# Second attention with late normalisation and shared score work, a loader that reads whole records, and all shared down products ahead of the strips

### What does this kernel compute?

```python
# L1 attention: q, k = elu(.) + 1, per head of 16 columns, running sums over positions
s = s + jnp.einsum('bhd,bhm->bhdm', k_i, v_i)
z = z + k_i
qs = jnp.einsum('bhd,bhdm->bhm', q_i, s)
qz = jnp.einsum('bhd,bhd->bh', q_i, z)[..., None]
values = qs / (qz + 1e-06)                     # then values @ Wo + bo, added to h
# L1 ffn
shared_out = silu(x @ sgw) * (x @ suw) @ sdw    # all tokens, inner width 512
topk_ids, topk_val = argmax(x @ gate_w), max(x @ gate_w)
xs = x * sigmoid(topk_val)[:, None]
order = argsort(topk_ids); sorted_x = xs[order]
d = grouped(silu(grouped(sorted_x, gw)) * grouped(sorted_x, uw), dw)   # one expert per token
out = shared_out + d[argsort(order)]            # added to h
```

### What does the change do?

1. Attention: q is no longer divided before the scores. The transposed inverse denominator is copied out of PSUM by ScalarE (`spread_evac`), and VectorE multiplies the attention's output by it while it takes that out of PSUM (`val_norm`, in place of ScalarE's `val_evac`). Two of the four score banks are preset by TensorE with 0 or -3e38 (identity times mask, bf16) and taken out by ScalarE with a Relu; VectorE masks the other two. Even and odd heads are added up in the same PSUM columns, so the output has 208 columns and not 416, and the output product two chunks and not four. The output bias is added to h in the stage before (`h2_bias`). The pipeline's lags are shorter (12 steps and not 14 on TensorE, 10 and not 12 on VectorE).
2. Loader: the three entries of a feed lie together and are read in one call, before the wait for the lane. The windows are read back by SyncE's queue: the first one between the first two feeds, the others behind the second feed.
3. All eight shared down products stand ahead of the first strips.

```diff
@@ sync
-            def feed(n, lane):
-                ...
-                e = sp.value_load(entry(n + T_EXPERT), min_val=0, max_val=EXPERTS - 1)
-                at = sp.value_load(entry(n + T_SLOT), min_val=0, max_val=(SLOTS - 1) * SLOT)
-                free = sp.value_load(entry(n + T_FREE), min_val=1, max_val=MAX_QUADS + 1)
+            def entry(n):
+                row = table[0:1, FEED * n:FEED * (n + 1)] if isinstance(n, int) else table[0:1, bass.ds(n * FEED, FEED)]
+                _, (e, at, free) = nc.values_load_multi_w_load_instructions(row, engines=[sp.engine], min_val=0, max_val=(SLOTS - 1) * SLOT)
...
+            def feed(of, lane):
+                e, at, free = of
                 sp.wait_ge(s["copied_dve"], free)
                 sp.wait_ge(s["copied_act"], free)
                 sp.dma_start(feeds_s[:, bass.ds(at, SLOT)], experts1[bass.ds(e, 1)]...).then_inc(lane_in[lane], 16)
 
-            for n in range(2):
-                feed(n, n)
+            def window(i):
+                q, end = (WINDOW_PARTS + (STILL,))[i:i + 2]
+                sp.dma_start(xw[:, q:end, :], sorted_x[q * 128:end * 128, :]...).then_inc(windows_in[i], 16)
+
+            feed(entry(0), 0)
+            second = entry(1)
+            sp.wait_ge(xs_sent, 16 * GROUPS)
+            window(0)
+            feed(second, 1)
+            for i in range(1, len(WINDOW_PARTS)):
+                window(i)
             feeds = sp.value_load(table[0:1, T_FEEDS:T_FEEDS + 1], min_val=1, max_val=FEEDS)
             with sp.Fori(0, feeds) as r:
                 for j in range(2):
+                    of = entry(r * 2 + (j + 2))
                     sp.wait_ge(lane_in[j], 16 * (r + (SLOTS // 2 + 1)))
                     nc.sync.nop().then_inc(s["loaded"], 1)
-                    feed(r * 2 + (j + 2), j)
+                    feed(of, j)
@@ tensor
             def scores(g):
+                if g >= 1:
+                    pe.wait_ge(s["sc_ready"], 2 * g)
+                    pe.wait_ge(s["relu_ready"], 2 * g)
+                for r in range(2, 4):
+                    mm(bank(r, 4, GT)[0:GT, :, :], eye_b, never.unsqueeze(1).to_broadcast([GT, 4, GT]), start=True, stop=False)
+                pe.wait_ge(s["q1_ready"], g + 1)
                 pe.wait_ge(s["k1_ready"], 2 * (g + 1))
-                pe.wait_ge(s["qn_ready"], g + 1)
-                if g >= 1:
-                    pe.wait_ge(s["sc_ready"], 4 * g)
...
             def av(g):
-                for b in range(4):
-                    for r in range(4):
-                        head = 8 * (b // 2) + 2 * r + b % 2
-                        sc = S[0:GT, g % 2, (r * 4 + b) * GT:(r * 4 + b + 1) * GT]
-                        last = mm(bank(4, 4, GT)[32 * r:32 * r + 32, b, :], vpad[0:GT, g, head, :], sc, start=True, stop=True,
-                                  tile_position=(0, 32 * r))
+                for c in range(DC):
+                    for odd in range(2):
+                        for r in range(4):
+                            at = r * 4 + 2 * c + odd
+                            last = mm(bank(4, DC, GT)[32 * r:32 * r + 32, c, :], vpad[0:GT, g, 8 * c + 2 * r + odd, :],
+                                      S[0:GT, g % 2, at * GT:(at + 1) * GT], start=(odd == 0), stop=(odd == 1),
+                                      tile_position=(0, 32 * r))
...
-                rows(6, lambda c: valT[:, c, :], lambda c: w1o_s[:, c, :], 4).then_inc(s["wo1_done"], 1)
+                rows(6, lambda c: valT[:, c, :], lambda c: w1o_s[:, c, :], DC).then_inc(s["wo1_done"], 1)
...
-            lagged(GROUPS + 6, [(wo1, 4), (spread, 1), (av, 3), (shared_first, 5), (tr3, 5), (logits_so_far, 6), (scores, 2), (den, 0)])
+            lagged(GROUPS + 4, [(av, 1), (logits, 4), (tr3, 3), (den, 0), (scores, 0), (wo1, 1), (spread, 0), (shared_first, 2)])
...
             def shared_down(g):
-                if g == 0:
-                    pe.wait_ge(s["hid_ready"], 2 * IC)
+                if g % (GROUPS // 2) == 0:
+                    pe.wait_ge(s["hid_ready"], 2 * IC - 1 if g == 0 else 2 * IC)
...
-            shared_down(0)
+            for g in range(GROUPS):
+                shared_down(g)
@@ the loop over quads q
-                if q == 0:
-                    shared_down(1)
-                elif q <= 3:
-                    shared_down(2 * q)
-                    shared_down(2 * q + 1)
@@ scalar
-            def val_evac(g):
...
-                A(valT[:, :, :].rearrange("p a t -> p (a t)"), bank(4, HALF), ACT.Copy).then_inc(s["val_ready"], 1)
+            def spread_evac(g):
...
+                A(spr, P[5][:, 32:32 + DC * GT].rearrange("p (c t) -> p c t", c=DC), ACT.Copy).then_inc(s["spr_ready"], 1)
+
+            def relu_scores(g):
...
+                for r in range(2, 4):
+                    A(S[0:GT, g % 2, r * 4 * GT:(r + 1) * 4 * GT], P[r][0:GT, 0:4 * GT], ACT.Relu).then_inc(s["relu_ready"], 1)
...
-            lagged(GROUPS + 5, [(expand, 1), (lambda g: g + 1 < GROUPS and exp1(g + 1), 0), (k_evac, 1), (val_evac, 3), (x3_evac, 5)])
+            lagged(GROUPS + 3, [(spread_evac, 1), (k_evac, 0), (x3_evac, 3), (lambda g: g + 1 < GROUPS and exp1(g + 1), 0), (relu_scores, 0), (expand, 0)])
@@ vector
+            def h2_bias(g):
+                V.tensor_tensor(h[:, g, :], h[:, g, :], bo1_s[0:GT, :], ALU.add).then_inc(s["h_biased"], 1)
...
-            def norm_q(g):
-                V.tensor_tensor(q1[:, :, gcol(g)], q1[:, :, gcol(g)], P[5][:, 32:32 + DC * GT]..., ALU.mult)
+            def val_norm(g):
...
+                V.tensor_tensor(valT, bank(4, DC, GT), spr, ALU.mult).then_inc(s["val_ready"], 1)
...
-                for r in range(4):
+                for r in range(2):
                     V.tensor_tensor(dst, bank(r, 4, GT)[0:GT, :, :], causal, ALU.mult).then_inc(s["sc_ready"], 1)
...
-                link(V.tensor_tensor(xr[:, 0, :], P[6][0:GT, 0:D], bo1_s[0:GT, :], ALU.add))
-                V.tensor_tensor(h[:, g, :], h[:, g, :], xr[:, 0, :], ALU.add).then_inc(s["h0_ready"], 1)
+                V.tensor_tensor(h[:, g, :], h[:, g, :], P[6][0:GT, 0:D], ALU.add).then_inc(s["h0_ready"], 1)
...
-            lagged(GROUPS + 4, [(mask_scores, 3), (inverse, 1), (h3_moments, 4), (norm_q, 1), (elu1, 0), (x3_scale, 4)])
+            lagged(GROUPS + 2, [(elu1, 0), (val_norm, 1), (h3_moments, 2), (inverse, 0), (mask_scores, 0), (x3_scale, 2)])
@@ vector, around the quads: the eight shared_rows likewise ahead of the loop, rows 0 and 1 between the copies for quad 0
@@ gpsimd
-            for i, q in enumerate(WINDOW_PARTS):
-                end = (WINDOW_PARTS + (STILL,))[i + 1]
-                pool.dma_start(xw[:, q:end, :], sorted_x[q * 128:end * 128, :]...).then_inc(windows_in[i], 16)
```

More of the change, by code:

```diff
@@ L53 @@
 BV0, BO0, NXB, BV1, BO1 = range(5)
-T_EXPERT, T_SLOT, T_FREE, T_QUAD = 0, EXPERTS, 2 * EXPERTS, 3 * EXPERTS
+FEED = 3
+T_QUAD = FEED * EXPERTS
 QUAD = LANES + 1
@@ L109, in tower @@
         tokw_s = kz[:, :, :].rearrange("p c t -> p (c t)")[:, 0:FC * D].rearrange("p (c n) -> p c n", c=FC)
-        w1o_s = carve(4 * D).rearrange("p (c n) -> p c n", c=4)
+        w1o_s = carve(DC * D).rearrange("p (c n) -> p c n", c=DC)
         gate_s = carve(DC * EXPERTS).rearrange("p (c n) -> p c n", c=DC)
@@ L119, in tower @@
         masks = carve(256 + 2 * GT)
-        tri = sb("tri", [GT, GT + 128], BF16)
+        tri = sb("tri", [GT, 3 * GT + 128], BF16)
+        eye_b, never = tri[:, GT + 128:2 * GT + 128], tri[:, 2 * GT + 128:3 * GT + 128]
         h = sb("h", [GT, GROUPS, D])
@@ L155, in tower @@
         rden = flat5[0:GT, DC * GT:DC * GT + HEADS]
+        spr = flat5[:, HALF + DC * GT:HALF + 2 * DC * GT].rearrange("p (c t) -> p c t", c=DC)
         zB = flat5[:, 0:2 * HALF].rearrange("p (a n) -> p a n", a=2)
-        valT = flat5[:, HALF:2 * HALF].rearrange("p (a t) -> p a t", a=4)
+        valT = flat5[:, HALF:HALF + DC * GT].rearrange("p (c t) -> p c t", c=DC)
         onehot_b = sb("onehot_b", [GT, GROUPS, EXPERTS], BF16)
@@ L173, in tower @@
         P = [ctx.enter_context(nc.psum_tensor(f"P{i}", [128, 512], F32)) for i in range(8)]
-        names = ("consts ident_in cls_in pat_in tokw_in w0_in wx_in w1_in gate_in shared_in bias_in brow_in route_in "
+        names = ("consts ident_in cls_in pat_in tokw_in w0_in wx_in w1_in gate_in shared_in bias_in brow_in route_in tri_in "
                  "zeroed tail_zero vpad_zero vec var_ready rstd_ready "
@@ L180, in tower @@
                  "wo_done n_ready wo_read tr1_done nT_ready n2T_ready xa_done xaT_ready up_done gelu_done down_done eoT_ready "
-                 "nx_done nx_sum nx_gelu x2_ready tr2_done x2T_ready qk1_done z1_ready v1_done v1_ready "
-                 "m1_ready exp1_done q1_ready z_scan qz_ready den_done den_read rden_ready rexp_ready spread_done qn_ready k1_ready sc_done sc_ready av_done val_ready wo1_done x3_ready tr3_done x3T_ready lg_done "
```

(125 more changed lines are left out.)

### What does the profiler show before the change?

One profiled execution on the slowest core, in us unless ns is written; L12 is line 12 of the kernel. 1 busy time (PEld: TensorE's weight loads), 2 busy tenths in 40 slices (PEclk: granted clock), 3 DMA queues, 4 the chain that ended last, 5 costly groups with the idle time before them and its releaser, 6 DMA issues.

```text
span 375.5 us, 6931 instructions
## 1 busy us (share of the span) xinstructions
PE 308.5 (82%) x2500; PEld 220.7 (59%) x2500; DVE 214.3 (57%) x605; ACT 128.7 (34%) x293; POOL 55.9 (15%) x76
## 2 busy tenths in 40 slices
PE   2996979389899999999727777899879999905767
PEld 1774558289799999989626555674434555301231
DVE  0453863334455557552557999848658767605643
ACT  1111234222324232322332333137157454605541
POOL 0121000110111011100000010112533111421140
PEclk9998989679999999999975999999999999965896
DMA  8999970005326513425880000000498998899121
GB/s 300 405 422 433 387 243 0 2 1 222 119 110 226 195 49 148 169 93 245 334 312 27 2 2 3 7 2 17 102 375 312 331 327 303 291 311 318 39 44 14
DMA packets 12443, 67.95 MB, mean 181 GB/s; under 512 B 1842, under 2 KB 6426, under 8 KB 8314
## 3 DMA queue, kind: packets, MB, share of 16 engines
q1 hardware_dynamic: 10106, 63.58, 45.3%
q0 software_dynamic: 2304, 3.94, 4.4%
HBM read 61.60 MB, written 5.91 MB: 180 GB/s over the span
## 4 chain that ended last, share of the span: by engine, by line
PE 55%; DVE 17%; DMA 14%; issue 5%; ACT 4%; POOL 3%; SPq 1%; DVEq 1%; ACTq 0%; POOLq 0%
PE P L327 16%; DMA arena<-experts_dram 9%; PE P L435 8%; PE P L447 8%; PE P L614 6%; DVE arena L1040 4%; PE P L361 3%; PE P L471 3%; PE P L423 2%; DMA vrow<-sorted_x 2%; POOL sorted_x L1269 2%; PE P L627 1%; DMA arena<-patches_dram 1%; DVE arena L972 1%; DVE arena L1013 1%
## 5 line engine op out<-in xcount | busy, mean ns | idle before, releaser
L327 PE MATMUL P<-arena 128*104 128x256 f32 x320 | 80.6, 395 | 10.2 <-DMA arena<-patches_dram 7.0
L327 PEld LDWEIGHTS P<-arena 128*104 128x104 f32 x320 | 52.8, 176 | 24.3 <-issue 7.6
L1258 POOL TENSOR_TENSOR rstd<-var,mhalf 104x1 f32<-104x1 f32 x40 | 21.9, 548 | 227.2 <-DVE var L895 227.2
L614 PE MATMUL P<-arena,cols 128*32 128x512 f32 x288 | 38.7, 686 | 17.6 <-ACT cols L825 16.0
L800 ACT ACTIVATE arena<-arena 128x1024 f32 x31 | 31.5, 1050 | 28.4 <-SPq L312 13.7
L614 PEld LDWEIGHTS P<-arena,cols 128*32 128x32 f32 x288 | 9.4, 124 | 40.5 <-issue 21.2
L447 PE MATMUL P<-arena 128*128 128x104 f32 x256 | 29.9, 275 | 2.4 <-ACT arena L749 2.4
L435 PEld LDWEIGHTS P<-arena 128*128 128x128 f32 x256 | 30.8, 197 | 1.3 <-issue 0.7
L447 PEld LDWEIGHTS P<-arena 128*128 128x128 f32 x256 | 29.7, 192 | 3.1 <-issue 1.4
L435 PE MATMUL P<-arena 128*128 128x104 f32 x256 | 30.7, 280 | 0.5 <-issue 0.5
L749 ACT ACTIVATE arena<-P,arena 128x104 f32<-128x104 f32 x64 | 17.0, 348 | 28.8 <-PE P L435 28.8
(11 more groups left out here) (198 smaller groups left out, 475.0 us busy)
## 6 DMA issues: line engine op xcount, KB each, us to landing
arena<-experts_dram SPq DMA_DIRECT2D x22, 1536.0 KB, 8.5
arena<-experts_dram SPq DMA_DIRECT2D x8, 2048.0 KB, 12.8
arena<-patches_dram SPq DMA_DIRECT2D x4, 624.0 KB, 6.4
sorted_x<-arena SPq DMA_DIRECT2D x1, 2056.0 KB, 35.5
arena<-shared_dram SPq DMA_DIRECT2D x1, 1536.0 KB, 32.6
arena<-w_dram SPq DMA_DIRECT2D x1, 1024.0 KB, 10.0
out_dram<-arena SPq DMA_DIRECT2D x1, 1024.0 KB, 33.6
out_dram<-h POOLq DMA_DIRECT2D x8, 104.0 KB, 6.1
```

Source lines behind the costliest of these rows:

```text
L327: last = mm(P[b][0:a.shape[1], col:col + D], a, rhs(c), start=(c == 0), stop=(c == chunks - 1))
L614: last = mm(P[b][part, :], xT[:, c, part], weights(u)[:, c * INNER:(c + 1) * INNER], start=(c == 0), stop=(c == DC - 1), tile_position=(0, ...
L1258: nc.gpsimd.tensor_tensor(rstd[:, :], var[:, :], mhalf[:, :], ALU.pow).then_inc(s["rstd_ready"], 1)
```

### How long did it take before?

| what | value |
|---|---|
| time, median of 3 | 375.92 us (375.4 to 375.99) |
| the profiled execution: own time, span | 377.25 us, 375.5 us |
| busy over the span | PE 308.5, DVE 214.3, ACT 128.7, POOL 55.9 us |
| 200 to 240 us (attention): DVE busy, PE busy | 35.5 us, 31.2 us |
| 280 to 320 us (first quads): PE busy, DMA share | 39.5 us, 0.89 |
| 320 to 340 us: PE busy, DMA share | 9.2 us, 0.91 |
| last feed lands | 350.4 us |

### What happened to the run time?

Change in run time: -4.0%.

The changed kernel takes 359.39 us (median of 10; 356.14 to 362.34), the kernel before, run beside it, 375.95 us (median of 10; 370.4 to 378.37). The ratio is 0.9601, 95% interval 0.9536 to 0.9665: 16.6 us less, where 8.5 us were forecast, and outside the stated range of 362.5 to 372.5.

The account below looks back on a forecast made before the run. VectorE was taken to bound the attention and the feeds the end. 6 us from the earlier slot release plus 2.5 us from the feeds' turns made 8.5 us, so 367.4 us, range 362.5 to 372.5.

Parts of the forecast that it names:

- The direction and the path of the forecast: Whole kernel: faster (chance 0.93), as earlier routing lets quad 3's last copy release a slot sooner for the last feeds.
- the turns of the feeds: Last feeds: reading the record beforehand takes perhaps 0.9 us off each of three turns left, 2.5 us in all.
- Attention, forecast about 12 us earlier routing: Attention: 5.2 us per step for 6.23, seven steps give 7 us, the shorter fill some 5 more.
- a loop of TensorE and ScalarE: Attention: with VectorE's step down to 4.9 us, ScalarE with two Relus loops with TensorE near 4.7 us.
- The strips start at about 280 us as before, and quad 3's copies end near 302 us: After routing: seven down products ahead cost the strips 12 us; without them between, quad 3's last copy ends 6 us earlier.
- The tail of 25 us stays: End of kernel: the 25 us behind the last feed's landing stay as they were.
- Little of it reaches the end directly: Routing to end: of the 12 us earlier routing little arrives directly, since seven down products ahead of the strips take 12 us.
- forecast at 6 us net: Slot release: with faster attention and down products moved ahead, quad 3's last copy ends near 302 us, 6 us won.

### Why was the prediction wrong?

The kernel became 16.6 us faster by the medians, and 14.9 us by the means behind the ratio, where 8.5 us were forecast. The main cause is the new attention: with the old one put back alone the changed kernel took 373.4 us in place of 359.4, since the slots for the last feeds then came free 12 us later (314.40 against 302.33). A feed is a 1.5 MB transfer of one expert's weights, issued by SyncE on one of two lanes once the transfer before it on that lane has landed. The direction and the path of the forecast were right. The term for the turns of the feeds was too small.

- **Attention, forecast about 12 us earlier routing: right.** A step went from 6.23 to 5.03 us (5.2 forecast), and the same routing product started 12.6 us earlier (255.25 to 242.68). Two of four masks and one addition per group left VectorE, which had been the limit; what sets a step now is a loop of TensorE and ScalarE, as was forecast for second place.
- **The strips start at about 280 us as before, and quad 3's copies end near 302 us: right.** They started at 278.99 us, and the feed that waits for that slot was issued at 302.33 us in place of 308.46: 6.1 us, where 6 were forecast.
- **The turns of the feeds, forecast 2.5 us: this step failed.** The prediction took 0.9 us off the gap of each of three turns (which is 2.7 us, written as 2.5), since the two lanes share DMA engines that looked 0.9 busy, and left the transfers as long as they were. Reading the record before the wait took the gap between a landing and the next issue from 2.26 to 0.30 us, 5.9 us over three turns. Four transfers in a row did not grow but fell from 35.2 to 31.7 us, as the share of DMA engines in use rose from 0.87 to 0.99. Together the last landing came 9.3 us sooner counted from the released feed. With only the late reading put back, the changed kernel took 368.1 us (364.7 without its two slowest of four) in place of 359.4, with a gap of 2.29 us and 33.1 us for the four transfers. With only the early reading put into the kernel before, it took 368.2 us against 375.0 (371.9 for the runs near its fastest). So by run times this step is worth 4 to 9 us, and the traces give its gaps alone 5.9.
- **The tail of 25 us stays: nearly.** It was 23.7 us. The gate and up products of quad 7 took 3.64 us and not 5.05, at a higher granted clock (0.86 against 0.80 mean over the tail).
- **"Little of it reaches the end directly": true only of two parts together.** The sentence was meant of the attention with the down products moved ahead, forecast at 6 us net. Apart, the two are large: the attention is worth 14 us, and the block of down products cost 4.5 us, since with them back between the strips the changed kernel took 354.9 us. Their net gain by run times, 9 us (368.2 with the early reading alone, 359.4 with everything), is also above 6; the traces show 6.1 of it at the release of the slots, so the rest lies behind it.

The measured outcome is then the sum of three parts, 15.6 us from 375.0 to 359.4 by the medians. The early reading won 6.8 us by the medians (375.0 to 368.2), though this is the least sure of the three. The attention, with the windows on SyncE's queue, won 13.4 us more (368.2 to 354.9). The block of down products gave back 4.5 us (354.9 to 359.4). A second pair of runs agrees on the last part: with the early reading and the old attention, the block and the windows' move together cost 5.2 us (368.2 to 373.4). The windows' move was never tried alone. If the parts add up, it changes under 1 us, since the attention with it gave 13.4 us and without it 14.1.

The DMA page of the Trainium skill, "DMA: Bandwidth & Descriptors", section "Anatomy of one DMA — SWDGE (gpsimd) path", says that DMA engines do not wait on semaphores: any wait is the issuing sequencer's, before it dispatches. The traces fit that: with three table reads by SyncE between landing and issue the share was 0.87 and 0.85, in the changed kernel without them 0.99.

It stays open why the transfers became shorter. GpSimd's queue moved 1.05 MB in the stretch of the last feeds before and 0.51 MB after, but that explains little of it. The median of the stretch's seven feeds, from issue to landing, was:

| reading | kernel | GpSimd's queue, MB | us |
|---|---|---|---|
| late | before | 1.05 | 8.7 |
| late | changed, late reading put back | 0.55 | 8.5 |
| early | before with the early reading alone | 0.87 | 8.1 |
| early | changed | 0.51 | 7.9 |

With the early reading a feed took 0.6 us less in either kernel, and with either reading it took 0.2 us less in the changed kernel, where GpSimd moved 0.3 to 0.5 MB less. Each figure is from one trace.

### What carries over to other kernels?

Where a stage is fed by two lanes, count the time from a landing to the next issue in full, even if the DMA engines look 0.9 busy, until a trace says otherwise; read whatever the next issue needs before the wait. Work moved ahead of a consumer that releases buffers delays the later loads: here the shared down products, moved ahead of the strips, delayed the end of quad 3's copies from 296.45 to 302.13 us and the end of the kernel by 4.5 us. Put such work where the consumer waits for data: TensorE still idled 11 us for quad 6, though no run moved the products there. Look for the release behind the last load, and price every change by what it does to that release.

### What was not expected of the hardware?

Two lanes of 1.5 MB transfers, with GpSimd's 0.51 MB beside them, kept the DMA engines at a share of 0.99 and 354 GB/s, and one transfer took no longer than with lanes that paused 2.3 us each turn (7.9 us mean against 8.3 us with the late reading and 8.8 us before). A single table entry read into SyncE's registers took about 0.65 us from one read to the next, so three of them are 1.9 us of the 2.26 us gap.
